# A graph layer with a mixture of experts: all experts on all rows, or chosen rows only

## What was changed

The router now works in plain float32. From each row's two choices VectorE and TensorE build lists: the first choices sorted by expert in 30 tiles of 128 slots (NP), then the second choices in 30 more (NS = 60 in all); a list that does not fill its last tile leaves empty slots. The normalised rows are stored to a DRAM table, and the residual to the output. For each tile GpSimd gathers 128 rows, three layers run in turn (transpose, split into high and low part, multiply, add the bias), and GpSimd scatters the gated result with an addition to the output in DRAM. Empty slots gather a row of zeros and write to spare output rows. The expert number of a tile is loaded into a register on TensorE and VectorE to choose weights and bias. The layers of different tiles overlap: in turn i, layer u is at tile i-2u-1.

The core of the diff:

```diff
+    SLOT = 128
+    PICKED = 4
+    GIVEN = 4
+    SCATTER_AFTER = 9
+    NP = (N + NX * (SLOT - 1)) // SLOT
+    NS = 2 * NP
 # SyncE
+            for g in range(NG):
+                sp.wait_ge(s_xn2, (g + 1) * TG)
+                for rows in SPLIT:
+                    sp.dma_start(x2_t[rows, g * TG:(g + 1) * TG, :], turn_rows[g % 3][rows, :, :]).then_inc(s_x2_out[g], 16)
+                for rows in SPLIT:
+                    sp.dma_start(out_t[rows, g * TG:(g + 1) * TG, :], resid[rows, g * TG:(g + 1) * TG, :]
+                                 ).then_inc(s_init, 16)
 # GpSimd
+            for i in range(NS + SCATTER_AFTER):
+                if i < NS:
+                    if i >= PICKED:
+                        pool.wait_ge(s_turned[0], i - PICKED + 1)
+                    nc.gpsimd.indirect_dma_start(
+                        out=picked[:, i % PICKED, :], out_offset=None, in_=x2_dram[:, :],
+                        in_offset=bass.IndirectOffsetOnAxis(ap=gather_row[:, i:i + 1], axis=0),
+                    ).then_inc(s_picked[i % PICKED], 16)
+                j = i - SCATTER_AFTER
+                if j >= 0:
...
+                    pool.wait_ge(s_y, j + 1)
+                    nc.gpsimd.indirect_dma_start(
+                        out=out[:, :], out_offset=bass.IndirectOffsetOnAxis(ap=out_row[:, j:j + 1], axis=0),
+                        in_=given[:, j % GIVEN, :], in_offset=None, compute_op=ALU.add,
+                    ).then_inc(s_out[j % GIVEN], 16)
 # TensorE
-                for e in range(NX):
-                    hidden(e, 0)
-                    if e:
-                        output(e - 1)
-                    hidden(e, 1)
...
+            def layer(u, j):
+                if u == 0:
+                    experts[j] = pe.value_load(expert_row[0:1, j:j + 1], min_val=0, max_val=NX - 1)
+                e = bass.ds(experts[j], 1)
...
+                for c in range(KC):
+                    for a, b in ((0, 0), (0, 1), (1, 0)):
+                        last = nc.tensor.matmul(out_bank, turned_hl[:, u, j % 2, a, c, :],
+                                                ew_sb[u][:, b, e, c, :].squeeze(1),
+                                                start=(u < 2 and c == 0 and a + b == 0),
+                                                stop=(c == KC - 1 and a == 1))
+                last.then_inc(s_layer[u], 1)
+            for i in range(NS + 5):
+                for u in range(3):
+                    if 0 <= i - 2 * u < NS:
+                        turn_rows_of(u, i - 2 * u)
+                for u in range(3):
+                    if 0 <= i - 2 * u - 1 < NS:
+                        layer(u, i - 2 * u - 1)
 # ScalarE
+            for i in range(NS + 6):
+                for u in range(3):
+                    j = i - 2 * u
+                    if 0 <= j < NS:
+                        act.wait_ge(s_turned[u], j + 1)
...
+                        nc.scalar.activation(turned_hl[:, u, j % 2, 0, :, :].rearrange("p c n -> p (c n)"),
+                                             TURNED_BANKS[u], ACT.Relu if u else ACT.Copy
+                                             ).then_inc(s_turn_hi[u], 1)
+                j = i - 5
+                if 0 <= j < NS:
+                    act.wait_ge(s_layer[2], j + 1)
...
+                    nc.scalar.activation(given[:, j % GIVEN, :], LAYER_BANKS[2][0], ACT.Copy,
+                                         scale=slot_gate[:, j:j + 1]).then_inc(s_y, 1)
 # VectorE, the one-hots of the lists, then the tiles
+            for b in range(NG):
...
+                ln.add(nc.vector.tensor_tensor(out=mine, in1=wide(tiles_of, b, NP), op=ALU.is_equal, ...))
+                ln.add(nc.vector.tensor_tensor(out=lane_hot[:, b % 2, :, :, :], in1=wide(lanes, b, SLOT), ...))
+                ln.wait()
+                ln.link(nc.vector.tensor_tensor(out=hot, in0=mine, in1=wide(choice_id, b, NP), op=ALU.mult))
+                nc.vector.tensor_tensor(out=mine, in0=mine, in1=wide(sv[:, 6:8, :], b, NP), op=ALU.mult).then_inc(s_chosen, 1)
+            for i in range(NS + 5):
+                for u in range(3):
...
+                            nc.vector.scalar_tensor_tensor(out=lo, in0=bank, scalar=0.0, in1=hi.bitcast(F32), op0=ALU.max,
+                                                           op1=ALU.subtract).then_inc(s_turn_lo[u], 1)
...
+                for u in range(2):
...
+                            experts[j] = dve.value_load(expert_row[0:1, j:j + 1], min_val=0, max_val=NX - 1)
...
+                        nc.vector.tensor_tensor(out=biased[:, u, j % 2, :], in0=LAYER_BANKS[u][j % 2],
+                                                in1=bias_bc[:, u, bass.ds(experts[j], 1), :].squeeze(1), op=ALU.add
+                                                ).then_inc(s_biased[u], 1)
```

More of the change, by code:

```diff
@@ L277, in gps_layer_kernel @@
         rt_g = sb("rt_g", [TR, TG])
-        gate_pad = sb("gate_pad", [TR, TG, 128])
-        win_iota_i = gate_pad[:, 0, 0:WIN].bitcast(I32)
-        gates_g = sb("gates_g", [TR, TG, NX])
+        NL = 2 * NX
+        counts = sb("counts", [TR, 1 + NL])
+        totals = sb("totals", [TR, 2, 1 + NL])
+        each = sb("each", [TR, 2, NL])
+        tiles_i = sb("tiles_i", [TR, NL], I32)
+        tiles_f = sb("tiles_f", [TR, NL])
+        ends = sb("ends", [TR, NL])
+        base = sb("base", [TR, NL])
         sv = sb("sv", [TR, 8, NT])
@@ L345, in gps_layer_kernel @@
         s_xn2 = sem("s_xn2")
-        s_tr2_mm, s_tr2_hi, s_tr2_ev = sem("s_tr2_mm"), sem("s_tr2_hi"), sem("s_tr2_ev")
+        s_tr2_mm, s_tr2_ev = sem("s_tr2_mm"), sem("s_tr2_ev")
+        s_x2_out = [sem(f"s_x2_out{g}") for g in range(NG)]
+        s_init = sem("s_init")
         s_rh_mm, s_rh_ev = sem("s_rh_mm"), sem("s_rh_ev")
@@ L447, in _, with expert_weights @@
                 sp.dma_start(t, w).then_inc(s_wffn, 16)
             sp.wait_ge(s_phase, 3)
-            for k, w in enumerate((ew1, ew2, ew3)):
-                for e in range(NX):
-                    i = k * NX + e
+            def expert_weights(items):
+                for i in items:
                     if i >= RAW:
                         sp.wait_ge(s_split, i - RAW + 1)
[L455 to L462, removed]
@@ L463, in _ @@
-            sp.wait_ge(s_out, 16 * len(PARTS) * NG * len(SPLIT))
+                    sp.dma_start(raw[:, i % RAW, :, :], chunked((ew1, ew2, ew3)[i // NX][i % NX, :, :])
+                                 ).then_inc(s_ew[i % RAW], 16)
+            expert_weights(range(RAW))
+            for k, b in enumerate((eb1, eb2)):
+                sp.dma_start(bias_bc[:, k, :, :], b.partition_broadcast(128)).then_inc(s_bias, 16)
+            expert_weights(range(RAW, 2 * NX + RAW))
+            for g in range(NG):
[5 more added lines that the diff above has]
+                                 ).then_inc(s_init, 16)
@@ L466, in _ @@
+            expert_weights(range(2 * NX + RAW, 3 * NX))
         @block.gpsimd
@@ L541, in _ @@
                     nc.gpsimd.tensor_tensor(out=lo, in0=whole, in1=hi.bitcast(F32), op=ALU.subtract).then_inc(s_split, 1)
+            for g in range(NG):
+                pool.wait_ge(s_x2_out[g], 16 * len(SPLIT))
+            pool.wait_ge(s_zero_out, 16)
+            pool.wait_ge(s_gather_rows, 1)
+            for i in range(NS + SCATTER_AFTER):
[8 more added lines that the diff above has]
+                if j >= 0:
+                    if j == 0:
+                        pool.wait_ge(s_init, 16 * len(SPLIT) * NG)
+                        pool.wait_ge(s_out_rows, 1)
+                    elif j == NP:
+                        for k in range(GIVEN):
+                            pool.wait_ge(s_out[k], 16 * len(range(k, NP, GIVEN)))
+                    pool.wait_ge(s_y, j + 1)
[3 more added lines that the diff above has]
+                    ).then_inc(s_out[j % GIVEN], 16)
+            for k in range(GIVEN):
+                pool.wait_ge(s_out[k], 16 * len(range(k, NS, GIVEN)))
         @block.tensor
@@ L704, in _ @@
             pe.wait_ge(s_phase, 5)
[L706 to L712, removed]
             def logits(g):
@@ L748, in _ @@
                         last.then_inc(s_tr2_mm, 1)
-                    pe.wait_ge(s_rsplit, 2)
                     for part, (t0, n) in enumerate(PARTS):
-                        pe.wait_ge(s_tr2_ev, turned * TG + min(t0 + n + 1, TG))
+                        pe.wait_ge(s_tr2_ev, turned * TG + t0 + n)
                         if turned:
                             pe.wait_ge(s_rh_ev, 2 * (turned - 1) + part + 1)
[L754 to L758, removed]
@@ L759, in _ @@
-            logits(NG - 1)
[L762 to L778, removed]
-                    for t in range(TG):
[L780 to L789, removed]
-                    hidden(e, 0)
-                    if e:
-                        output(e - 1)
-                    hidden(e, 1)
-                    if e in GATES_AFTER:
-                        part = GATES_AFTER.index(e)
```

(183 more changed lines are left out.)

233 lines of the change are left out of this document (113 added, 120 removed).

## What the kernel has to compute

```python
x = x + gnn(xn, src, dst, edge_weight) + mix(xn)          # xn = layernorm(x)
f = layernorm(x)
p = softmax(relu(f @ router_w1 + router_b1) @ router_w2 + router_b2)   # 6 experts
top_w, top_i = top_k(p, 2)
routing = softmax(top_w)
h1 = relu(f @ expert_w1[e] + expert_b1[e])                # for every expert e
h2 = relu(h1 @ expert_w2[e] + expert_b2[e])
y[e] = h2 @ expert_w3[e] + expert_b3[e]
x = x + sum over the two chosen e of routing[e] * y[e]
```

## The kernel as it stood

| | us |
|---|---|
| median of three runs | 1020.04 (1017.9 to 1021.38) |
| the profiled execution's own time | 1019.9 |
| its span | 1018.1 |
| TensorE busy (matmul) | 904.7 (89%) |
| VectorE busy | 550.7 (54%) |
| ScalarE busy | 359.8 (35%) |
| GpSimd busy | 436.4 (43%) |

### Its profile

How to read it: one execution, slowest core, us unless ns; L and a number is a source line. 1 busy time by engine, 2 the same in 40 slices (tenths; PEclk the granted TensorE clock), 3 DMA queues, 4 the chain that set the end, 5 groups by cost and what they waited for, 6 DMA issues and landing times.

```text
span 1018.1 us, 17947 instructions
## 1 busy us (share of the span) xinstructions
PE 904.7 (89%) x5537; PEld 802.3 (79%) x5537; DVE 550.7 (54%) x1729; ACT 359.8 (35%) x910; POOL 436.4 (43%) x478
## 2 busy tenths in 40 slices
PE   0589888889999979989989859679999999999998
PEld 0356666786987967977978748579999999999997
DVE  4654443452556525535634696845555655565555
ACT  1312111113222211212211234237557467567564
POOL 3277777777777777777775440400000000000000
PEclk9999999778999979979979979659999999999999
DMA  7764444333333333333332220100000000000000
GB/s 180 159 200 125 149 132 124 104 107 104 106 104 103 104 106 100 106 104 103 103 105 81 71 75 1 41 1 1 1 26 0 11 14 0 25 0 0 25 0 25
DMA packets 40219, 74.52 MB, mean 73 GB/s; under 512 B 8753, under 2 KB 25597, under 8 KB 40189
## 3 DMA queue, kind: packets, MB, share of 16 engines
q0 software_dynamic: 19200, 52.45, 18.2%
q1 hardware_dynamic: 17615, 18.20, 6.4%
q10 hardware_dynamic: 3374, 3.48, 1.1%
HBM read 64.51 MB, written 6.40 MB: 70 GB/s over the span
## 4 chain that ended last, share of the span: by engine, by line
PE 47%; POOL 24%; issue 14%; DVE 8%; DMA 3%; ACT 2%; SPq 1%; POOLq 0%; DVEq 0%; ACTq 0%
POOL ring L504 24%; PE ps_big L710 13%; PE ps_row L710 9%; PE ps_agg L710 7%; PE ps_agg L580 5%; PE ps_big L670 5%; PE ps_tr L710 2%; PE ps_row L733 2%; PE ps_row L679 1%; DMA resid<-in_x 1%; DMA window_starts<-low_i 1%; PE ps_row L563 1%; ACT el_e L957 1%; DVE resid L1239 1%; PE ps_big L637 1%
## 5 line engine op out<-in xcount | busy, mean ns | idle before, releaser
L504 POOL DMA_INDIRECT ring<-xn_rows,src_g x400 | 387.5, 969 | 150.8 <-issue 146.1
L580 PEld LDWEIGHTS ps_agg<-ring 125*128 125x128 f32 x1600 | 211.9, 210 | 50.6 <-issue 37.8
L580 PE MATMUL ps_agg<-ring 125*128 125x64 f32 x1600 | 213.0, 292 | 34.3 <-DMA ring<-xn_rows,src_g 32.0
L954 ACT ACTIVATE hidden_hl<-ps_big,eb_sb 128x376 fp32r<-128x376 f32 x120 | 69.1, 575 | 119.3 <-PE ps_big L710 119.1
L1038 DVE TENSOR_SCALAR ring<-win_iota,rel_g,w_g 125x64 f32<-125x64 f32 x412 | 102.8, 333 | 0.7
L710 PE MATMUL ps_row<-ew_hl,hidden_hl 128*125 128x256 f32 x480 | 88.6, 282 | 1.0 <-DVE resid L1315 1.0
L710 PEld LDWEIGHTS ps_row<-ew_hl,hidden_hl 128*125 128x125 f32 x480 | 73.0, 186 | 3.0 <-DVE resid L1315 3.0
L710 PE MATMUL ps_big<-hidden_hl,ew_hl 128*128 128x376 f32 x360 | 69.6, 343 | 6.0 <-DVE hidden_hl L1302 6.0
L1317 DVE SCALAR_TENSOR_TENSOR resid<-ps_row,gates_g,resid 125x256 f32 x120 | 58.0, 483 | 23.7 <-PE ps_row L710 23.6
L710 PE MATMUL ps_big<-x_hi,ew_hl 128*128 x240 | 68.2, 345 | 0.0
L957 ACT ACTIVATE el_e<-ps_big,eb_sb 128x376 f32<-128x376 f32 x120 | 68.1, 567 | 0.0
(11 more groups left out here) (192 smaller groups left out, 1584.4 us busy)
## 6 DMA issues: line engine op xcount, KB each, us to landing
ring<-xn_rows,src_g POOLq DMA_INDIRECT x400, 2.8
raw<-in_ew SPq DMA_DIRECT2D x18, 256.0 KB, 2.6
cols<-arena SPq DMA_DIRECT2D x5, 625.0 KB, 4.3
resid<-in_x SPq DMA_DIRECT2D x5, 560.0 KB
xn_rows<-ring SPq DMA_DIRECT2D x3, 560.0 KB
out_rows<-resid SPq DMA_DIRECT2D x5, 336.0 KB
xn_rows<-rows SPq DMA_DIRECT2D x2, 560.0 KB
out_rows<-resid SPq DMA_DIRECT2D x5, 224.0 KB
```

The source lines that it names most:

```text
L504: nc.gpsimd.indirect_dma_start(out=msg_pad[:, c, :], out_offset=None, in_=xn_dram[:, :], in_offset=bass.IndirectOffsetOnAxis(ap=src_g[:, h ...
L580: last = nc.tensor.matmul(ps_agg[:, q % 2, k * WIN:(k + 1) * WIN], msg[:, place * QC + c, k * 128:(k + 1) * 128], onehot[:, place * QC + c ...
L954: nc.scalar.activation(hi[:, m, at:at + width], bank, ACT.Relu, bias=bias)
```

## On the chip

Faster: a run takes 8.8% less time than it did.

The changed kernel takes 929.85 us (median of four runs, 928.89 to 931.46) against 1019.69 us: a ratio of 0.9119, with a 95% interval of 0.9108 to 0.9131. The profiled execution's span is 926.8 us, 91.3 us less than before.

The account below looks back on a forecast made before the run. The prediction took TensorE to bound the kernel from about 677 us to the end. Its terms, 677 + 33 (lists) + 240 (turns) + 6 (final scatters), gave 956 us on the span; it forecast 955 us, range 905 to 1005 us.

Parts of the forecast that it names:

- start of what is new: Where the change begins to act: about 677 us into the span, from there to the end TensorE bounds the kernel.
- lists and first gather: Ahead of the experts: building the lists, new and wholly exposed, with the table and the first gather, about 33 us together.
- turns: Expert stage: 65 turns, with the filling and draining, at 3.7 us a tile, 240 us.
- last scatter and its landing: End of the kernel: the scatters add about as much as the final stores now take, 6 us.
- The turn: Expert stage: one tile taken at 3.7 us, for work handed in order between three engines, register loads, a gather and a scatter.
- TensorE's own work: Expert stage: 19 products of 256 columns at 0.119 us and six transposes at 0.107 us, 2.9 us a tile.
- way to end slower: Expert stage: adding scatters far dearer than gathers, or register loads stalling TensorE; 5 us a turn, about 1040 us; slower 0.10.
- The scatters: Expert stage, GpSimd: a gather and a scatter a tile, 1.35 us each with idle time, 2.7 us together.
- The router stage: Router: dropping the low parts gives back some 5 us; the added constants at the start cost about that much.
- The steps ahead of the one-hots: List building: some 25 linked VectorE steps of about 0.33 us each.
- The five blocks: List building: five blocks of one-hots, near 2.7 us each.
- the table and the first gather: End of list building: counted within the 33 us for the lists, with no size of their own.

## Review

### Why the prediction was right, and which of its terms were off

The main cause: TensorE bounds the expert stage before and after, at the same pace (357 and 361 matmuls in 50 us at full clock), and choosing rows cut its matmuls in the stage from 2391 to 1500 in the records. That took the experts from 340.7 to 226.5 us. The lists that choosing needs gave 38.0 us of it back, the router stage added a gain of 15.9 us in the profiled executions. That TensorE sets the pace was shown by taking matmuls alone away: with one product of three left out, and every transfer and hand-over kept, the kernel took 908.4 us instead of 929.9.

The forecast of 955 us (905 to 1005) held 929.85 us. Its direction was right, and so was its reason, less work on the engine that bounds the stage. What it expected to set the pace afterwards was not. The sum of its terms was 956 us, the span 926.8 us:

| term, us | forecast | measured |
|---|---|---|
| start of what is new | 677 | 662.3 |
| lists and first gather | 33 | 38.0 |
| turns | 240 | 219.5 |
| last scatter and its landing | 6 | 7.0 |

**The turn (one tile through the loop), forecast at 3.7 us and 3.37 us in the mean.** TensorE's own work had been put at 2.9 us, and the forecast did not expect that pace: 0.8 us were to come on top for hand-overs and for the number loaded into a register. Instead TensorE still sets the turn, busy 49.90 of 50 us in the middle of the stage, with 3.46 us over the first 50 turns. Both parts were off, in opposite senses, so that it is partly luck that 3.7 us lies so near. TensorE needs 3.3 us even with no register loads: layers of six products take 0.72 us and six transposes 0.66 us, as reckoned, but the third layer, whose bias is added by a matmul, takes 0.31 + 0.91 us where seven products at 0.119 us were reckoned as 0.83. Why six matmuls take 0.91 us behind the bias was not isolated. The hand-over between the three engines costs none of this: with a product left out, plain scatters and fixed experts a turn came down to 2.58 us over the first 50, which is GpSimd's own need (2.56 us).

**The register loads.** The forecast's way to end slower had them stall TensorE until a turn takes 5 us, 1.3 us more. They do stall it, but by far less: with the experts fixed beforehand and no load, the kernel took 914.0 us, 16 us less, 0.18 us of it in each turn and 5 us in the filling.

**The scatters.** They were priced like a gather, 1.35 us with the idle time around it, 2.7 us for both. A scatter that adds is busy 1.59 us, a gather 0.99 us, so GpSimd needs 3.18 us a turn with its idle times of 0.30 us. It stayed just under TensorE's pace. When one product was left out, this became the limit. For the end the forecast took the 6 us of the final stores; in the trace of before 3.4 us follow the last addition, and the last scatter with its landing took 7.0 us.

**The router stage, forecast to gain 5 us that the start would give back.** In the profiled executions it gained 15.9 us, and the start lost nothing: the stage began at 584.2 us, before at 587.2 us. The 25 subtractions dropped there took 0.42 us each on VectorE, 10 us together, of which the forecast counted about half. With them put back alone the stage was about 76 us, between 67.5 us and 83.4 us, and the kernel took 936.9 us, 7 us more than the changed one. The rest was not isolated; the rows show TensorE's clock in it. Before, the router's last two groups of matmuls ran at a granted clock of 0.50 and took 3.49 and 3.51 us, where an earlier one took 1.97 us at 1.00; in the changed kernel the last group ran at 1.00. Other traces of the same router code had that group at 0.50, and a stage of 70.5 to 73.1 us. So this gain is not one fixed number.

**The lists, forecast at 33 us.** They took 38.0 us, and here too two terms were off in opposite senses. The steps ahead of the one-hots took 8.0 us, as reckoned. The five blocks had been put at 13.5 us and took 24.6 us; some 11 us were left for the table and the first gather, which took 5.5 us. In the blocks not VectorE's one-hots (2.84 us a block) but TensorE set the pace, with 100 records of matmuls in 21.6 us: it had been busy for 0.98 us of the 13 us before, and its granted clock was 0.50, the lower of its two levels (1.2 of 2.4 GHz). That the clock makes them slow was shown with unused matmuls ahead of them: at 1.00 ten took 1.06 us instead of 2.13. That run, at 932.2 us, gained nothing, as the added work itself held the lists back.

### What to carry to other kernels

Computing only chosen rows pays by the instructions left on the engine that bounds the stage, not by the share of rows: a third of the expert rows became 63% of the matmul records (1500 of 2391). Each tile has 18 products, but also six transposes, as its rows are turned again for each layer, and a matmul for the bias; and 60 tiles are worked where 6250 chosen rows would fill 49. Write down what the lists cost before the first tile as a term of its own, and look at the clock there, for the engine that has just been idle does that work. After such a change look for the engines right behind the one that bounds: here a register load on TensorE's own queue made 0.18 us of each turn, and GpSimd with an adding scatter needed 3.18 us of a turn of 3.46 us. And before a stage's gain is put down to an edit, compare the granted clock of its rows: the same router code took 67.3 to 73.1 us.

### What the hardware showed that was not expected

An indirect scatter that adds is dearer to GpSimd than one that writes: 1.59 against 0.99 us for the same 128 rows, with all else alike.

A register load on an engine's own queue is not hidden by the work queued ahead of it, though TensorE was busy 49.9 of 50 us. The load takes 0.45 us on TensorE (0.30 to 0.59) and 0.30 us on VectorE. The Trainium skill, "DMA: Bandwidth & Descriptors", section on latency and other measured facts, puts the floor of such a load at about 600 ns; the measured loads are shorter.

While GpSimd split the last expert weights, VectorE's steps of the softmax went from 0.32 us up to 1.31 us, but only element-wise operations with two tensors that ran beside a split; reductions of the same size kept their 0.31 us. VectorE, then GpSimd, of the kernel after in order of time:

```profile
658.12 0.68 DVE L1368 TENSOR_TENSOR values<-values,sv 125x150 f32<-125x150 f32 x1
658.83 1.31 DVE L1369 TENSOR_TENSOR values<-values,rev 125x150 f32<-125x150 f32 x1
660.17 0.31 DVE L1371 TENSOR_REDUCE sv<-values 125x25 f32<-125x150 f32 x1
```

```profile
658.71 1.26 POOL L599 TENSOR_TENSOR ew_hl<-raw,ew_hl 128x512 fp32r<-128x512 f32 x1
659.94 0.67 POOL L597 CAST ew_hl<-raw 128x512 fp32r<-128x512 f32 x1
```

That is the 3.8 us by which softmax and choices grew: these splits, which had been done by then in the kernel before, now fall on them, as their weights are fetched after the rows have been stored. The Trainium skill, "SBUF — State Buffer", section "Who interferes with whom", says that a VectorE instruction with two inputs in SBUF contends with a GpSimd instruction that reads SBUF, and that a reduction does not; the trace agrees, with 1.31 against 0.31 us.
